# A two-layer graph network on one core: new step order for two engines, weight splitting on Pool, first group transposed on TensorE

**Profiler page.** One profiled execution on the slowest core, in us unless ns is written; L12 is line 12 of the kernel. 1 busy time (PEld: TensorE's weight loads), 2 busy tenths in 40 slices (PEclk: granted clock), 3 DMA queues, 4 the chain that ended last, 5 costly groups with the idle time before them and its releaser, 6 DMA issues.

```text
span 2851.4 us, 41124 instructions
## 1 busy us (share of the span) xinstructions
PE 2726.8 (96%) x14400; PEld 2453.3 (86%) x14400; DVE 1658.9 (58%) x3394; ACT 699.5 (25%) x1131; POOL 109.2 (4%) x207
## 2 busy tenths in 40 slices
PE   5999999999999999999989999999999999999997
PEld 4888888888888888888878888888888888888886
DVE  5655566555666555655565555565555565555656
ACT  3332222232222222222232222122221122211121
POOL 0000000000000000000000000000000000000000
PEclk9999999999999999999999999999999999999998
DMA  7432223332223332233262222222221222221311
GB/s 171 103 89 82 77 69 78 77 93 82 74 62 79 88 87 80 64 79 89 52 138 51 61 61 57 59 64 58 60 58 50 70 50 61 61 62 54 72 39 57
DMA packets 574473, 207.97 MB, mean 73 GB/s; under 512 B 514272, under 2 KB 532704, under 8 KB 574432
## 3 DMA queue, kind: packets, MB, share of 16 engines
q1 hardware_dynamic: 574432, 207.43, 29.8%
HBM read 125.57 MB, written 77.59 MB: 71 GB/s over the span
## 4 chain that ended last, share of the span: by engine, by line
PE 78%; DVE 8%; SPq 5%; DMA 3%; ACT 3%; issue 2%; ACTq 0%; DVEq 0%
PE pm L580 54%; PE pm L632 14%; PE pu L620 5%; PE pc L649 5%; SPq L370 4%; DVE side L814 3%; DMA ebd<-us 2%; ACT side L709 1%; DVE turned L751 1%; DVE side L818 1%; DVE side L820 1%; DVE et L739 1%; SPq L496 1%; ACT et L716 1%; DMA vec<-in_L_gnn_W_lin_dram 0%
## 5 line engine op out<-in xcount | busy, mean ns | idle before, releaser
L580 PE MATMUL pm<-ht,wt 128*128 128x512 f32 (+1 forms) x7488 | 1616.2, 374 | 39.1 <-DVE ht L739 35.2
L580 PEld LDWEIGHTS pm<-ht,wt 128*128 128x128 f32 x7488 | 1322.4, 189 | 276.7 <-issue 29.2
L632 PE MATMUL pm<-wt,ht 128*128 128x384 f32 x4608 | 828.8, 336 | 50.8 <-DVE hl L739 45.6
L632 PEld LDWEIGHTS pm<-wt,ht 128*128 128x128 f32 x4608 | 800.7, 189 | 61.2 <-DVE hl L739 55.8
L739 DVE TENSOR_TENSOR gt<-pm,gt 128x512 fp32r<-128x512 f32 x384 | 265.2, 691 | 725.7 <-ACT gt L695 724.7
L695 ACT CAST gt<-pm 128x512 fp32r<-128x512 f32 x384 | 224.4, 584 | 1074.0 <-PE pm L580 1073.3
L739 DVE TENSOR_TENSOR hl<-pm,hl 128x384 fp32r<-128x384 f32 x256 | 141.1, 551 | 267.4 <-ACT hl L700 266.4
L700 ACT CAST hl<-pm 128x384 fp32r<-128x384 f32 x256 | 122.2, 477 | 458.5 <-PE pm L632 458.4
L620 PEld LDWEIGHTS pu<-gt,ht 128*128 128x128 f32 x1536 | 210.7, 195 | 9.6
L620 PE MATMUL pu<-gt,ht 128*128 128x256 f32 x1536 | 214.3, 282 | 0.0
L649 PE MATMUL pc<-hl,et 128*128 128x386 f32 (+1 forms) x768 | 160.6, 344 | 20.8 <-DVE et L739 18.8
(11 more groups left out here) (59 smaller groups left out, 726.0 us busy)
## 6 DMA issues: line engine op xcount, KB each, us to landing
rows<-h_dram SPq DMA_DIRECT2D x512, 96.0 KB, 3.0
side<-in_x_dram SPq DMA_DIRECT2D x126, 384.0 KB, 3.4
h_dram<-side SPq DMA_DIRECT2D x126, 384.0 KB, 2.4
out_dram<-side SPq DMA_DIRECT2D x62, 384.0 KB, 2.6
mask<-in_adj_dram SPq DMA_DIRECT2D x32, 128.0 KB, 2.5
ebd<-us SPq DMA_DIRECT2D x64, 64.0 KB, 2.4
side<-in_L_gnn_W_left_dram SPq DMA_DIRECT2D x10, 384.0 KB, 4.0
side<-in_L_gnn_W_right_dram SPq DMA_DIRECT2D x10, 384.0 KB, 4.2
```

What stands on the lines that cost most here:

```text
L580: last = nc.tensor.matmul(pm[:, k % M_BANKS, t0 * P:t1 * P], wt[:, lr, a, kc, oc * P:(oc + 1) * P], ht[:, kc, t0:t1, b, :], start=(kc == 0 ...
L632: last = nc.tensor.matmul(pm[:, j % M_BANKS, 0:HALF], ht[:, kc, t, a, :], wt[:, LIN, b, kc, half * HALF:(half + 1) * HALF], start=(n == 0) ...
```

**Old kernel.**

| What | us |
|---|---|
| Median of three runs (2850.4 to 2854.54) | 2854.38 |
| The profiled execution, its own time | 2853.21 |
| Its span, first to last instruction | 2851.4 |
| PE busy in the span | 2726.8 (96%) |
| PEld busy | 2453.3 (86%) |
| DVE busy | 1658.9 (58%) |
| ACT busy | 699.5 (25%) |
| POOL busy | 109.2 (4%) |
| DMA, mean busy share of q1 | 29.8% |

**Task.**

```
h = jnp.maximum(_layernorm(x, axis=-1), 0.0)
for l in range(2):
    u_left  = (h @ swapaxes(h @ W_left[l].T, 1, 2)) / sqrt(768)
    u_right = (h @ swapaxes(h @ W_right[l].T, 1, 2)) / sqrt(768)
    u = u_left * triu(adj, k=0) + u_right * swapaxes(triu(adj, k=1), 1, 2)
    e = exp(u) * adj
    attention = e / (sum(e, axis=2) + 1e-10)
    ctx = attention @ (h @ W_lin[l].T + b_lin[l])
    h = relu(layer_norm(ctx, ln_a[l], ln_b[l]))
out = x + h
```

**Patch.** Four things are done.

**Order within a group.** In `iteration_steps` TX(0) stands first. U is cut in two: UC is ScalarE's copying, for both pairs in a row, and U is VectorE's part, of which the second pair now stands behind H(1,0). T is cut in two: T is ScalarE's cast, TL is VectorE's low part; T(0) stands ahead of U(0), and TL(0), TL(1) stand behind EM and ET. H(1,1) stands ahead of EX. The two `ebd` DMAs of EP are issued by ScalarE, no longer by SyncE. TensorE's list is the same.

**Low parts of weight blocks on Pool.** For V and W steps Pool does the subtraction that VectorE did, 128 x 768 from SBUF, in step order with its powers. The lin block's transpose (TW) and its split (W) are steps of their own, put at different places of the list.

**First group.** Its four normalised tiles aren't stored, loaded and turned on VectorE. TensorE transposes them (P(t): six transposes of 128 x 128 against an identity that Pool makes in `us`) into `pc` in two halves; ScalarE casts each half, VectorE subtracts. Tiles 0 and 1 come ahead of M0's first half, tiles 2 and 3 between the halves. With `rows` free there are five staging slots for the first layer's weights.

**Second layer.** Seven V blocks go with the lin projections (one of them ahead of the first), five with M0 to M4, and the six lin blocks with M5 to M10, where before lin and V blocks came in turn from M0 to M10.

```diff
-STAGES = 3
+STAGES = 5
...
-    steps = [("H", 0, 0), *v[0], ("H", 0, 1), ("S", 5), ("U", 0), ("U", 1), ("TX", 0), ("H", 1, 0), ("EX",), ("EM",),
-             ("EP",), ("T", 0), ("H", 1, 1), ("adj",), *v[1], ("TX", 1), ("H", 2, 0), ("T", 1), *v[2], ("ET",),
-             ("TX", 2), ("H", 2, 1), ("C", 0), *v[3], ("H", 3, 0), ("T", 2), ("TX", 3), *v[4], *v[5], ("T", 3),
-             ("H", 3, 1), ("C", 1)]
+    steps = [("TX", 0), *v[0], ("H", 0, 0), *v[1], ("H", 0, 1), ("S", 5), ("UC", 0), ("UC", 1), ("T", 0), ("U", 0),
+             ("H", 1, 0), *v[2], ("U", 1), ("H", 1, 1), ("EX",), ("EM",), ("EP",), ("TL", 0), ("TX", 1), ("adj",),
+             ("H", 2, 0), ("T", 1), ("ET",), *v[3], ("TL", 1), ("TX", 2), ("H", 2, 1), *v[4], ("C", 0), ("H", 3, 0),
+             ("T", 2), *v[5], ("TL", 2), ("TX", 3), ("T", 3), ("TL", 3), ("H", 3, 1), *v[6], ("C", 1)]
...
+    first = [("X", 0, 1), ("X", 1, 1), ("N", 0, 1), ("N", 1, 1), ("P", 0), ("X", 2, 1), sides[0], ("P", 1), ("N", 2, 1),
+             ("X", 3, 1), ("N", 3, 1)]
+    second = [("P", 2), ("P", 3), sides[1], sides[2]]
     extra = {k: [sides[k + 3]] for k in range(9)}
...
+    for k, more in {3: "t0", 4: "w0", 5: "t1", 6: "w1 t2", 7: "w2 t3", 8: "w3 t4", 9: "w4 t5", 10: "w5"}.items():
+        extra[k] = extra.get(k, []) + third(more)
...
-    mixed = [sides[7], lins[0], sides[8], lins[1], sides[9], lins[2], sides[10], lins[3], sides[11], *lins[4:]]
-    late = {k: [step] for k, step in enumerate(mixed)}
-    change = iteration_steps(True, False, sides[:6], late)
-    change.insert(change.index(("C", 1)), sides[6])
+    late = {k: [sides[k + 7]] for k in range(5)}
+    for k, more in {5: "t0", 6: "w0 t1", 7: "w1 t2", 8: "w2 t3", 9: "w3 t4", 10: "w4 t5 w5"}.items():
+        late[k] = third(more)
+    change = iteration_steps(True, False, sides[:7], late)
...
+                    if kind == "V":
+                        i = w_index(first, step)
+                        _, mat, ob = step
+                        at = slice(ob * P, (ob + 1) * P)
+                        pool.wait_ge(v_hi, kind_count(first, step))
+                        nc.gpsimd.tensor_tensor(wt[:, mat, LO, :, at], w_stage(i)[1].rearrange("p (c n) -> p c n", c=KC),
+                                                wt[:, mat, HI, :, at].bitcast(F32), ALU.subtract).then_inc(v_split, 1)
...
+                    if kind == "P":
+                        t = step[1]
+                        pe.wait_ge(x_norm, t + 1)
+                        row = row_slot(0, t)
+                        for half in range(2):
+                            pe.wait_ge(c_clear, 2 * t + half - 1 + C_BANKS)
+                            for j in range(KC // 2):
+                                kc = half * KC // 2 + j
+                                last = nc.tensor.transpose(pc[:, half, j * P:(j + 1) * P], row[:, kc * P:(kc + 1) * P],
+                                                           ident)
+                            last.then_inc(c_full, 1)
...
+                    elif kind == "EP":
+
+                        act.wait_ge(e_masked, G + 1)
+                        for b in range(2):
+                            own = slice(b * S, (b + 1) * S)
+                            act.dma_start(ebd[b::2, :, own], us[own, :, :]).then_inc(e_moved, 16)
```

More of the change, by code:

```diff
@@ L98, in regions, with third @@
     sides = [("V", m, b) for b in range(6) for m in (LEFT, RIGHT)]
[L99 to L103, removed]
+    def third(names):
+        return [("TW" if name[0] == "t" else "W", LIN, int(name[1])) for name in names.split()]
+    first = [("X", 0, 1), ("X", 1, 1), ("N", 0, 1), ("N", 1, 1), ("P", 0), ("X", 2, 1), sides[0], ("P", 1), ("N", 2, 1),
+             ("X", 3, 1), ("N", 3, 1)]
+    second = [("P", 2), ("P", 3), sides[1], sides[2]]
     extra = {k: [sides[k + 3]] for k in range(9)}
     extra[1] = extra[1] + [("A",)]
-    for j in range(6):
-        extra[3 + j] = extra[3 + j] + [lins[j]]
-    parts = [(-1, 0, False, start + m_phase_steps(extra, 2))]
+    for k, more in {3: "t0", 4: "w0", 5: "t1", 6: "w1 t2", 7: "w2 t3", 8: "w3 t4", 9: "w4 t5", 10: "w5"}.items():
+        extra[k] = extra.get(k, []) + third(more)
+    early = m_phase_steps(extra, 2)
+    at = early.index(("M", 0, 2, 4))
+    parts = [(-1, 0, False, first + early[:at] + second + early[at:])]
     half = groups // 2
@@ L424, in _ @@
                     load_weights(t // 2)
-            load_weights(2)
+            for i in range(2, STAGES):
+                load_weights(i)
             load_adjacency(0, 0)
@@ L438, in walk @@
                         X = G + step[2]
[L439 to L450, removed]
+                        if first + step[2] > 0:
+                            sp.wait_ge(x_norm, tile_count(X, t + 1))
+                            sp.dma_start(tile_rows(h0, X, t), row_slot(X, t)).then_inc(n_stored[t % 2], 16)
+                            if t < 3 and (first >= 0 or t > 0):
+                                sp.wait_ge(n_stored[(t + 1) % 2], 32 * X + 16 * ((t + 1) // 2) - 32)
@@ L455, in walk @@
                                 load_h(h0, X, t - 2)
+                    if kind == "P" and step[1] < 2:
+                        sp.wait_ge(c_full, 2 * step[1] + 2)
+                        load_rows(1, step[1])
                     if kind == "TX":
                         t = step[1]
-                        if t < 2 and first + 1 < PER:
-                            sp.wait_ge(n_stored[row_sem(N, t + 2)], row_count(N, t + 2))
-                            if t == 0 and norms and first >= 0:
+                        if t == 0 and first + 1 < PER:
+                            for i in range(2):
+                                sp.wait_ge(n_stored[i], norm_count(N, 2 + i))
+                            if norms and first >= 0:
@@ L531, in _ @@
         def _(pool):
+            nc.gpsimd.memset(ident, 0.0).then_inc(const_base, 1)
             nc.gpsimd.memset(until[:], 1.0).then_inc(const_base, 1)
@@ L755, in walk @@
                         low_part(ht_tile(t, LO), by_graph(turned[:]), ht_tile(t, HI)).then_inc(ht_split, 1)
-                    elif kind == "W":
-                        _, mat, ob = step
-                        i = w_index(first, step)
+                    elif kind == "P":
+                        t = step[1]
+                        for half in range(2):
+                            dve.wait_ge(p_hi, 2 * t + half + 1)
+                            low_part(ht_half(t, half, LO), by_graph(pc[:, half, 0:HALF]),
+                                     ht_half(t, half, HI)).then_inc(c_clear, 1)
+                    elif kind == "TW":
+                        i = w_index(first, block_of(step))
```

130 lines of the change are left out of this document (73 added, 57 removed).

**Predicted.** TensorE, busy 96%, was taken as the bound, with only its waits open. Gains 63.8 (groups) + 6.9 (15th) + 14.7 (start) + 3.9 (second layer) + 0 (last group) = 89.3 of span 2851.4; forecast 2765 us, range 2750 to 2800.

**After the run.** New time over old: 0.967, so faster.

The changed kernel takes 2759.01 us (median; 2757.33 to 2764.73) against 2853.78 before: ratio 0.967, 95% interval 0.966 to 0.969. Its profiled execution took 2759.22 with a span of 2757.2, so 94.2 of the 2851.4 went; the prediction had 89.3, the time 2765, the range 2750 to 2800.

A forecast was written before the change was run, and what follows sets the result against it.

The forecast's parts named there:

- hl: Ordinary group: H(2,0)'s low part of the lin projection comes in time, so TensorE's 1.44 us wait goes.
- et, and the 2.2: Ordinary group: `ebd` issued by ScalarE, not behind SyncE's loads, so C0 starts at 374.27, not 376.48; 2.2 us per group.
- SyncE's queue is passed to the good: Ordinary group: the loads for tiles 2 and 3 go out earlier; no gain was counted for it.
- The rival on issuing: Issuing `ebd` holds ScalarE and delays all behind it, `et` too; group gains 1.8 to 0.9, total 2777 to 2803; chance 0.17.
- its formula: C0 comes at 369.75 + 2d + 2.8 for an issue price d on ScalarE.
- T3's low part: End of a group: VectorE may finish it too late for M0's second half; up to 0.4 us per group lost.
- Group 14: The 15th group, whose `ebd` DMAs stood behind two weight loads, becomes an ordinary one: 6.9 us gained.
- group 15: Layer change: M0's second half starts 5.6 us earlier, 1.7 given back by the late last lin load; 3.9 gained.
- Group 0: Counted among 29 ordinary groups gaining 2.2 us each; predicted length 84.4.
- The start: First group turned on TensorE: M0's halves at 14.6 and 23.3, group 0's lin projection at 79.7; 14.7 us gained.
- the two `gt` waits (3.9) go with the low parts that leave VectorE: Before group 0's lin projection: 58.3 us from M0's second half shrinks to 54.4 as Pool takes the low parts.
- Pool and VectorE hold each other: Both weight phases: Pool's blocks double to 3.4 us, start gains 7, layer change loses 6, total 2783; chance 0.16.

The follow-up runs named there:

- a2: The changed kernel with the old step order in every group, ScalarE still issuing the `ebd` transfers: 2856.6 us.
- a3: The changed kernel with the old step order and the `ebd` transfers issued by SyncE: 2838.5 us.
- a1: The changed kernel with the `ebd` transfers issued by SyncE again, new step order kept: 2759.4 us.
- f1: The changed kernel with each `ebd` transfer cut in two, so ScalarE issues four of half the size per group: 2794.1 us.
- after_again: The changed kernel itself, unaltered, run once more: 2759.4 us.
- d1: The changed kernel with three staging slots for weight blocks in place of five: 2769.8 us.
- b1: The changed kernel with the low parts of all weight blocks back on VectorE at the same steps: 2753.96 us, ratio 0.9636 to the kernel before.

**Why the prediction was right, and where it was not.**

- **hl.** Right as worked out: the wait of 1.44 is gone in every group, and a2 and a3 bring it back with the order.
- **et, and the 2.2.** The time of C0 was right, its reason was not: that part of the hit is luck. I took 2.2 where no wait at all, 2.45, is what came: 2.42 a group (86.69 to 84.27). The step that credited ScalarE with the issue fails by a1, for the new order; the order alone moves SyncE's loads away. It stood in the step itself ("SyncE's queue is passed to the good"), and I didn't ask whether the queue was then empty at the mask product (in a1 SyncE's loads end at 769.60, and `ebd` goes out at 775.18). The price of issuing was right: 0.63 to 0.67 each, 0.03 after the mask product, 0.38 of slack.
- **The rival on issuing** decides nothing in this order (the wait on `et` is gone), but its formula is right: f1 loses 0.93 where it gives 0.9. a2 shows the hold in the old order.
- **T3's low part** costs nothing: no wait on `ht` after the start.
- **Group 14** gained 7.1 (6.9 predicted), **group 15** 3.5 (3.9), the latter by other terms than mine. M0's second half waits no more. The last lin load landed and was turned 7.0 after its issue, not 9.3, but M11 waited 3.06 behind the block chain and then ran at 1.2 GHz (7.08 us), neither of which I had priced. No run has the second layer's old block order, so what that part is worth alone stays open; in a3 groups 15 and 16 take 2.8 longer than before.
- **Group 0** was counted as ordinary; it lost 4.7 instead. The mis-sized term: DMAs in flight. The three vector loads are now issued 5.6 to 6.8 ahead of `ebd`; before, they were issued at 101.42 to 102.53 and `ebd` at 111.67, 9 to 10 later. It is the new order that brings them together, and not the start, 17 us earlier: a3 has that start and the old order, there `ebd` goes out at 95.26, 8.7 to 9.9 behind the vectors, and group 0 takes 87.27. I followed the transfer's issuer and not what else is in the queues at that moment.
- **The start.** M0 at 14.51 and 22.03 (14.6 and 23.3 predicted), Pool's blocks 1.80 to 1.88 in the first weight phase (1.7). Two small sums of the prediction don't come out of their terms: three transposes are at most 1.4, not 1.8 (4.18 / 18, halved, times 12), and M0's second half in the layer change is 5.4 early, not 5.6 (2.2 + 3.24). The first moves no term of the forecast, the second 0.2. The Trainium skill's ratio (GPSIMD Engine Reference, Performance versus the Vector engine), 1.96, made 1.9; measured 1.85 against 0.95, 1.95. Group 0's lin projection came at 77.19, 79.59 in after_again (79.7 predicted). The 2.4 between the two executions is the clock at the start, granted clock in the seventh column:

```profile
22.03:30.00 7.97, 7.97 (x44) 6.97 (x45) 1.49 (x3) 3.40 (x6) 5.52 (x4) 1.00 0.44 113
...
22.91:30.00 7.09, 7.09 (x33) 6.50 (x34) 0.69 (x1) 2.07 (x4) 5.37 (x3) 0.76 0.39 113
```

  The first is the changed kernel (2.4 GHz throughout), the second the same program again (partly 1.2 GHz, after the same idle of 1.24). So the sum for the start was right to 0.1 in one execution and 2.5 short in the other. Its working was not: "the two `gt` waits (3.9) go with the low parts that leave VectorE" is refuted by d1, where Pool has them and TensorE waits 7.6 on `gt` before group 0. What took them away, but for 0.87, are the five slots, which the diff shows and which I did not cost; in b1, with the low parts back on VectorE and five slots, no wait on `gt` is left there.
- **Pool and VectorE hold each other.** Pool's blocks don't double, so the rival's price didn't come. VectorE is held instead. VectorE's operation and Pool's block beside it, in two of the four places where this is seen in the first weight phase:

```profile
30.17 1.94 DVE L856 TENSOR_TENSOR mask<-mask,beyond 128x256 f32<-128x256 f32 x1
...
29.98 1.85 POOL L593 TENSOR_TENSOR wt<-rows,wt 128x768 fp32r<-128x768 f32 x1 [2.25 <-ACT wt L753]
...
12.86 1.56 DVE L962 SCALAR_TENSOR_TENSOR col<-xmom,col 128x1 f32<-128x1 f32 x1
...
12.61 1.80 POOL L593 TENSOR_TENSOR wt<-side,wt 128x768 fp32r<-128x768 f32 x1
```

  The mask product takes 0.38 in b1 with no Pool block beside it; here it ends 0.28 after Pool's block does. The operation of one column takes 0.15 elsewhere. The Trainium skill (SBUF — State Buffer, Who interferes with whom) says that whichever starts first has the port pair for its whole instruction, where VectorE reads two inputs from SBUF; both pairs of rows agree. No wait of TensorE is put down to these operations.

**What to carry to other kernels.**

When a hand-written order lets an engine's queue run empty at the critical moment, the issuer of a transfer no longer matters, and on a compute engine an issue is instructions that everything behind it pays: test order and issuer apart. A transfer that starts earlier meets other transfers: list what is in the DMA queues at the new time, above all for a small transfer on the critical path. A term may come out right for a wrong reason; only undoing one part at a time (Pool, slots, issuer) showed which parts of this change earn and which cost.

**What was new of the hardware.**

- A transfer of 64 KB landed after 2.2 us in nearly all groups and after 6.9 behind some 1.6 MB of vector and x loads issued 4.7 to 6.8 us before it and the first `rows` loads, though another engine issued it. The Trainium skill (DMA: Bandwidth & Descriptors, Issuing engines are not separate DMA queues) has transfers of all engines run on the same 16 DMA engines; this agrees.
- A VectorE operation on 128x1 elements took 1.56 us, 0.15 otherwise, beside a Pool block that had begun 0.25 before it.
- Two executions of one program differ by 2.4 us by the clock at the start (77.19 and 79.59 to the same matmul), and group 16 by 2.2 (84.38 and 86.57, granted clock 1.00 and 0.97): behind the layer change's waits the low clock fell on group 15's last block in one and on group 16 in the other. Differences of 2 to 3 us between single executions of this kernel say nothing by themselves.
